# Attention and gate kernel on eight cores: first weight loads moved among the first rows of x, constants moved behind them

## The chip, the cores and the metric

The kernel runs on all 8 cores of one Trainium2 chip, each with its own rows of the sequence; the cores exchange nothing. The metric is the device time of the slowest core in microseconds, as the median of several runs.

## The reference

The input x has 8192 rows of 2048 features. The kernel must compute a layer norm, an attention block with a window of 1024 and soft-capped scores, and a gate from a binarized weight:

```python
xn = layernorm(x)                                  # per row, eps 1e-5
q, k, v = xn @ Wq.T, xn @ Wk.T, xn @ Wv.T          # 16 heads of 128
scores = 30 * tanh(q @ k.T / sqrt(128) / 30)
p = softmax(where((j <= i) & (i - j < 1024), scores, -inf))
s = (p @ v) @ Wo.T
bw = where(weight >= 0, 1, -1) * mean(abs(weight), axis=1)
g = silu(xn @ bw.T + bias)
out = x + s * g
```

## The kernel before

Each core takes a slab of 2048 rows: the 1024 rows before its own and its own 1024. Engine programs are written out by hand, one function for each engine, and meet only at semaphores; every engine does its instructions strictly in the order written.

The first stage brings in the slab as 16 tiles of 128 rows (1024 KB each, `xbuf`, a ring of six buffers, L148). SyncE issues the first six loads at once and each later one when GpSimd has normalized the tile six earlier (L147). The path of a tile t is: DVE takes its statistics (four `bn_stats` at L496, L499, L501); ScalarE makes the reciprocal deviation with a Ln and an Exp (`rstd`, L422 and L424); GpSimd makes the shift (L185) and the normalized bf16 tile `xn_tm` (L190); TensorE transposes it in 16 pieces (L273); ScalarE copies the result into `xn_fm` (`x_evict`, L429), the feature-major array that all projections read. ScalarE's program is `rstd(0)`, then `rstd(t+1)` and `x_evict(t)` by turns.

TensorE first transposes tiles 0 to 3. Then come 20 projection tiles of the first head pair, T = 0 to 19, with `x_transpose(4 + T)` behind each of the first twelve. T = 0 and 1 are of V (L291, 32 matmuls each) and wait for the load of Wv; T = 2 is the first of K (L281) and waits for the load of Wk; T = 16 is the first that needs Wq:

```python
if T == 0:
    e.wait_ge(R["w_ld"][w_v(0) % NW], w_val(w_v(0)))
if T == 2:
    e.wait_ge(R["w_ld"][w_k(0) % NW], w_val(w_k(0)))
```

The weights are f32 in memory and are cast to bf16 by GpSimd's own DMAs as they are loaded (L181, 1024 KB written and twice that read; `wring`, a ring of five slots). GpSimd issues them between its tiles: Wv after tile 0, Wk after tile 2, Wq after tile 8, the next Wk and Wv after tiles 13 and 15. Four constants are loaded by ScalarE's queue ahead of everything (L415 to L418): `ident` for the transposes, `tri` for the masks, `meanm` for the gate's scales, and `vcol`, which marks the valid rows and is copied into column 128 of `v_aug` (L491) ahead of the statistics. TensorE (L260) and DVE (L489) both start with a wait for all four.

After the first head pair the kernel runs seven more (projections, scores, softmax, values), then the gate's product with the binarized weight, then the product with Wo and the final sum. TensorE's order there is fixed too.

Of the kernel before, what the change touches and what calls it, by code (L numbers as in the profile page):

```python
# [7 lines left out]
F32 = mybir.dt.float32  # L8
BF16 = mybir.dt.bfloat16
U8 = mybir.dt.uint8  # L10
AF = mybir.ActivationFunctionType
# [14 lines left out]
VP = 130  # L26

SEMS = (
    "const_ld", "x_st", "x_mv", "x_rstd", "x_nmr", "xn_done", "xtr_mm", "xev",
    "ones_set", "proj_mm", "ev_act", "ev_dve", "s_mm", "tanh_done", "exp_done", "mask_done",  # L30
    "pv_mm", "rc_done", "norm_done", "o_tr", "abs_acc", "sgn_done", "bias_half", "u_done",
    "th_done", "z_done", "out_done", "x_log",
)
SEM_RINGS = {"x_ld": NXB, "w_ld": NW, "bias_ld": 4, "xr_ld": 4, "y_st": 4}

# [1 line left out]
def build_nc():  # L37
    nc = bass.Bass("TRN2", target_bir_lowering=False)
# [4 lines left out]
    wv = nc.dram_tensor("wv", [8, 128, 16, 256], F32, kind="ExternalInput").ap()  # L43
# [5 lines left out]
    identh = nc.dram_tensor("identh", [128, 128], BF16, kind="ExternalInput").ap()  # L49
# [7 lines left out]
    v_aug = [nc.alloc_sbuf_tensor(f"v_aug{p}", [128, 16, 2, VP], BF16) for p in range(2)]  # L57
# [5 lines left out]
    ident = nc.alloc_sbuf_tensor("ident", [128, 128], BF16)  # L63
    meanm = nc.alloc_sbuf_tensor("meanm", [128, 128], F32)
    vcol_sb = nc.alloc_sbuf_tensor("vcol_sb", [128, 16, 1], BF16)
    stats = nc.alloc_sbuf_tensor("stats", [128, 2, 24], F32)
    mv = nc.alloc_sbuf_tensor("mv", [128, 16, 6], F32)
    acc = nc.alloc_sbuf_tensor("acc", [128, 2, 512], F32)
    alpha_b = nc.alloc_sbuf_tensor("alpha_b", [128, 512], F32)
    bias0 = nc.alloc_sbuf_tensor("bias0", [128, 512], F32)  # L70
# [42 lines left out]
    def w_v(g):  # L113
        return 3 * g + 1
# [13 lines left out]
    def w_tile(n):  # L128
        return wring[:, n % NW]
# [49 lines left out]
    def prog_gpsimd(e):  # L179
        def load(n, src):  # L180
            e.dma_start(out=w_tile(n), in_=src.rearrange("p a b -> p (a b)")).then_inc(R["w_ld"][n % NW], 16)  # L181

        for t in range(16):
            e.wait_ge(S["x_rstd"], t + 1)
            e.tensor_scalar(mv[:, t, 4:5], mv[:, t, 0:1], mv[:, t, 3:4], -1.0, ALU.mult, ALU.mult).then_inc(  # L185
                S["x_nmr"], 1)
            e.wait_ge(S["x_nmr"], t + 1)
            if t >= NXT:
                e.wait_ge(S["xtr_mm"], t - NXT + 1)
            e.tensor_scalar(xn_tm[:, t % NXT], xbuf[t % NXB][:], mv[:, t, 3:4], mv[:, t, 4:5],  # L190
                            ALU.mult, ALU.add).then_inc(S["xn_done"], 1)
            if t == 0:
                load(w_v(0), wv[0])
            if t == 2:
                load(w_k(0), wk[0])
            if t == 8:
                load(w_q(0), wq[0])
            if t == 13:
                load(w_k(1), wk[1])
            if t == 15:  # L200
                load(w_v(1), wv[1])
        e.wait_ge(S["proj_mm"], 16)
        load(w_q(1), wq[1])
        load(w_k(2), wk[2])
        e.wait_ge(S["proj_mm"], 20)
        load(w_v(2), wv[2])
        for g in range(1, NG):
            e.wait_ge(S["proj_mm"], 20 * g + 8)
            if g == 7:
                load(w_f(1, 0), wf[1, :, 0:8])  # L210
            else:
                load(w_q(g + 1), wq[g + 1])
            e.wait_ge(S["proj_mm"], 20 * g + 16)
            if g == 7:
                load(w_f(1, 1), wf[1, :, 8:16])
            elif g == 6:
                load(w_f(0, 0), wf[0, :, 0:8])
            else:
                load(w_k(g + 2), wk[g + 2])
            e.wait_ge(S["proj_mm"], 20 * g + 20)  # L220
            if g == 7:
                load(w_f(2, 0), wf[2, :, 0:8])
            elif g == 6:
                load(w_f(0, 1), wf[0, :, 8:16])
            else:
                load(w_v(g + 2), wv[g + 2])
        e.wait_ge(R["bias_ld"][0], 16)
        e.tensor_scalar(bias_of(0), bias_of(0), 0.5, 0.0, ALU.mult, ALU.add).then_inc(S["bias_half"], 1)
        for ob in range(4):
            e.wait_ge(S["bias_half"], ob + 1)  # L230
            for tc in range(8):
                n = 8 * ob + tc
                e.wait_ge(S["ev_dve"], T_ffn(ob, 1 + tc) - 19)
                e.tensor_tensor(ubuf[:, n % 2], ubuf[:, n % 2], bias_of(ob), ALU.add).then_inc(S["u_done"], 1)  # L234
                if ob < 3 and tc == 4:
                    e.wait_ge(R["bias_ld"][ob + 1], 16)
                    e.tensor_scalar(bias_of(ob + 1), bias_of(ob + 1), 0.5, 0.0, ALU.mult, ALU.add).then_inc(
                        S["bias_half"], 1)

            e.wait_ge(S["proj_mm"], T_ffn(ob, 8) + 1)  # L240
            if ob == 0:
                load(w_f(2, 1), wf[2, :, 8:16])
                load(w_f(3, 0), wf[3, :, 0:8])
            elif ob == 1:
                load(w_f(3, 1), wf[3, :, 8:16])
                load(w_o(0, 0), wo[0, :, 0:8])
            elif ob == 2:
                load(w_o(0, 1), wo[0, :, 8:16])
                load(w_o(1, 0), wo[1, :, 0:8])
            else:  # L250
                load(w_o(1, 1), wo[1, :, 8:16])
                load(w_o(2, 0), wo[2, :, 0:8])
        e.wait_ge(S["proj_mm"], T_out(7) + 1)
        load(w_o(2, 1), wo[2, :, 8:16])
        load(w_o(3, 0), wo[3, :, 0:8])
        e.wait_ge(S["proj_mm"], T_out(15) + 1)
        load(w_o(3, 1), wo[3, :, 8:16])

    def prog_tensor(e):
        e.wait_ge(S["const_ld"], 16 * 4)  # L260

        def bank_free(T):
            if 2 <= T < 22:
# [76 lines left out]
        def attention(g, i):  # L340


            if i < 18:
                scores(g, i)
            for u in range(4):
                if i == L[u] + 2:
                    values(g, u)
# [20 lines left out]
        for g in range(1, NG):  # L368
            for t in range(20):
                T = 20 * g + t  # L370
                if t == 0:
                    e.wait_ge(R["w_ld"][w_k(g) % NW], w_val(w_k(g)))
                if t == 8:
                    e.wait_ge(R["w_ld"][w_v(g) % NW], w_val(w_v(g)))
                if t == 16:
                    e.wait_ge(R["w_ld"][w_q(g) % NW], w_val(w_q(g)))
                if t < 8:
                    k_tile(g, T, t // 4, t % 4)
                elif t < 16:
                    v_tile(g, T, t - 8)  # L380
                else:
                    q_tile(g, T, (t - 16) // 2, (t - 16) % 2)
                attention(g - 1, t)
        for ob in range(4):
            T = T_ffn(ob, 0)
            bank_free(T)
            e.wait_ge(S["abs_acc"], 8 * (ob + 1))
            for i in range(2):
                m = e.matmul(pr_ps[:, T % 2], meanm[:], acc[:, i], start=(i == 0), stop=(i == 1))  # L389
            m.then_inc(S["proj_mm"], 1)  # L390
            attention(7, 9 * ob)
            e.wait_ge(S["sgn_done"], 2 * (ob + 1))
            for tc in range(8):
                T = T_ffn(ob, 1 + tc)
                bank_free(T)
                for dk in range(16):
                    m = e.matmul(pr_ps[:, T % 2], xn_fm[:, dk, 1024 + tc * 128:1024 + tc * 128 + 128],  # L397
                                 w_half(w_f(ob, dk // 8))[:, dk % 8], start=(dk == 0), stop=(dk == 15))
                m.then_inc(S["proj_mm"], 1)
                attention(7, 9 * ob + 1 + tc)  # L400
# [11 lines left out]
            m.then_inc(S["proj_mm"], 1)  # L412

    def prog_scalar(e):
        e.dma_start(out=ident[:], in_=identh).then_inc(S["const_ld"], 16)  # L415
        e.dma_start(out=tri[:], in_=trih).then_inc(S["const_ld"], 16)
        e.dma_start(out=meanm[:], in_=meanh).then_inc(S["const_ld"], 16)
        e.dma_start(out=vcol_sb[:], in_=vcol).then_inc(S["const_ld"], 16)  # L418
# [67 lines left out]
        gate(31)  # L486

    def prog_vector(e):
        e.wait_ge(S["const_ld"], 16 * 4)  # L489
        for h in range(2):  # L490
            m = e.tensor_copy(v_aug[0][:, :, h, 128:129], vcol_sb[:])  # L491
        m.then_inc(S["ones_set"], 1)
        for t in range(16):
            e.wait_ge(R["x_ld"][t % NXB], 16 * (t // NXB + 1))
            for c in range(4):
                m = e.bn_stats(stats[:, t % 2, 6 * c:6 * c + 6], xbuf[t % NXB][:, 512 * c:512 * c + 512])  # L496
            m.then_inc(S["x_st"], 1)
            e.wait_ge(S["x_st"], 2 * t + 1)
            e.bn_aggr(mv[:, t, 0:2], stats[:, t % 2]).then_inc(S["x_st"], 1)  # L499
            e.wait_ge(S["x_st"], 2 * t + 2)  # L500
            e.tensor_scalar(mv[:, t, 5:6], mv[:, t, 1:2], EPS, None, ALU.add).then_inc(S["x_mv"], 1)  # L501

        e.wait_ge(S["xn_done"], 16)
        for h in range(2):
# [179 lines left out]
```

## Time and profile before

| | |
|---|---|
| median of 3 runs | 1000.18 us (999.07 to 1000.35) |
| profiled execution, its own time | 1002.25 us |
| its span, slowest core (core 7) | 1000.7 us |
| spans of all cores | 989.1 to 1000.7 us |
| TensorE busy | 939.5 us, 94% of the span |
| DVE / ScalarE / GpSimd busy | 364.8 / 361.9 / 111.2 us |
| first projection tile starts on core 7 | 46.45 us |

Times within the profile count from the first instruction of a core. "Idle before" is the time an engine stood still ahead of a row, and behind the arrow is what released it.

### The profile page before, as it was taken

Reading aid. Unit: us, or ns where it says so; the run is one execution under the profiler, and the core shown is the slowest. Engines: PE = TensorE matmul, PEld = TensorE weight load, DVE = VectorE, ACT = ScalarE, POOL = GpSimd, SP = SyncE. Lnnn points to the kernel's source line nnn. Section 1 sums busy time; section 2 is a strip of 40 time slices with the busy share of each in tenths; the row PEclk is TensorE's granted clock in tenths of the full one; section 3 lists DMA queues with packets and bytes.
Section 4 is the critical chain, followed back from the end, with each engine's and each line's share of the span. In section 5 each row is a group of like instructions: output and inputs, shape, how many; then the busy total and the mean of one; then the engine's idle time right before and its main releaser. Section 6 shows DMA issues by size and latency. Waiting matters only on the chain.

```text
span 1000.7 us, 16197 instructions; the slowest of 8 cores (989.1 to 1000.7 us)
## 1 busy us (share of the span) xinstructions
PE 939.5 (94%) x6416; PEld 573.0 (57%) x6416; DVE 364.8 (36%) x732; ACT 361.9 (36%) x406; POOL 111.2 (11%) x112
## 2 busy tenths in 40 slices
PE   0499999999999999999999999999998988989998
PEld 0376547855864875685586578558644543434343
DVE  1772012222232222222222222363268887332433
ACT  0466254434434443442544344344365621100000
POOL 0545000000000000000000000000033334400000
PEclk9999999999999999999999999999999999999899
DMA  8796542140222322204122220402244163298763
GB/s 257 162 298 142 90 80 48 23 79 11 44 49 48 54 48 49 41 13 77 20 54 48 48 48 12 90 6 48 49 80 64 37 122 52 33 175 171 179 201 127
DMA packets 35915, 81.96 MB, mean 82 GB/s; under 512 B 19712, under 2 KB 19968, under 8 KB 28672
## 3 DMA queue, kind: packets, MB, share of 16 engines
q0 software_dynamic: 5760, 41.95, 25.4%
q1 hardware_dynamic: 29504, 38.81, 13.5%
q8 instruction: 52, 0.85, 0.3%
q10 hardware_dynamic: 576, 0.17, 0.1%
q14 instruction: 23, 0.19, 0.1%
HBM read 110.27 MB, written 8.39 MB: 119 GB/s over the span
## 4 chain that ended last, share of the span: by engine, by line
PE 88%; DMA 7%; DVE 3%; issue 1%; POOL 0%; ACT 0%; ACTq 0%; DVEq 0%; SPq 0%; POOLq 0%
PE pr_ps L291 23%; PE pr_ps L281 22%; PE pr_ps L300 11%; PE pr_ps L397 10%; PE pr_ps L410 8%; PE o_ps L335 6%; PE s_ps L320 5%; DMA xr<-xs 3%; DMA vcol_sb<-vcol 2%; DMA wring<-wv 2%; PE s_ps L273 1%; PE s_ps L323 1%; DVE acc L517 1%; PE pr_ps L389 1%; DVE xn_fm L583 0%
## 5 line engine op out<-in xcount | busy, mean ns | idle before, releaser
L438 ACT ACTIVATE s_ps<-s_ps 128x1024 f32<-128x1024 f32 x144 | 145.2, 1008 | 343.3 <-PE s_ps L320 203.1
L291 PE MATMUL pr_ps<-wring,xn_fm 128*128 128x256 bf16 x2048 | 235.3, 274 | 5.3 <-DMA wring<-wv 5.3
L281 PE MATMUL pr_ps<-xn_fm,wring 128*128 128x512 bf16 x1024 | 231.3, 379 | 0.0
L291 PEld LDWEIGHTS pr_ps<-wring,xn_fm 128*128 128x128 bf16 x2048 | 200.2, 98 | 35.7 <-issue 5.5
L281 PEld LDWEIGHTS pr_ps<-xn_fm,wring 128*128 128x128 bf16 x1024 | 99.0, 98 | 111.5
L444 ACT ACTIVATE ebuf<-s_ps 128x1024 bf16<-128x1024 f32 x144 | 147.5, 1024 | 21.2 <-ACT s_ps L438 0.9
L410 PE MATMUL pr_ps<-wring,o_fm 128*128 128x512 bf16 x512 | 116.6, 392 | 8.1 <-DVE om L620 8.1
L397 PE MATMUL pr_ps<-wring,xn_fm 128*128 128x512 bf16 x512 | 114.2, 380 | 0.6 <-DVE wring L523 0.4
L300 PE MATMUL pr_ps<-xn_fm,wring 128*128 128x512 bf16 x512 | 114.1, 379 | 0.0
L565 DVE CAST k_fm<-pr_ps 128x512 bf16<-128x512 f32 x56 | 38.7, 692 | 178.5 <-PE pr_ps L281 178.5
L568 DVE CAST v_aug<-pr_ps 128x512 bf16<-128x512 f32 x56 | 38.7, 692 | 156.9 <-PE pr_ps L291 156.9
L410 PEld LDWEIGHTS pr_ps<-wring,o_fm 128*128 128x128 bf16 x512 | 51.2, 100 | 73.3 <-issue 16.5
L397 PEld LDWEIGHTS pr_ps<-wring,xn_fm 128*128 128x128 bf16 x512 | 49.9, 98 | 61.1 <-issue 3.6
L300 PEld LDWEIGHTS pr_ps<-xn_fm,wring 128*128 128x128 bf16 x512 | 49.8, 98 | 58.7
L320 PE MATMUL s_ps<-q_fm,k_fm 128*128 128x512 bf16 (+3 forms) x288 | 80.7, 344 | 0.0
L335 PEld LDWEIGHTS o_ps<-v_aug,ebuf 128*128 128x128 bf16 x1152 | 68.1, 97 | 6.6 <-issue 0.2
L335 PE MATMUL o_ps<-v_aug,ebuf 128*128 128x129 bf16 x1152 | 70.6, 219 | 0.0
L517 DVE TENSOR_REDUCE acc<-wring 128x128 f32<-128x1024 bf16 x32 | 61.3, 1914 | 0.0
L273 PE MATMUL s_ps<-ident,xn_tm 128*128 128x128 bf16 x256 | 20.1, 241 | 33.8 <-POOL xn_tm L190 30.3
L496 DVE BATCH_NORM_STATS2 stats<-xbuf 128x6 f32<-128x512 f32 x64 | 39.6, 681 | 20.3 <-DMA xbuf<-xs 20.2
L572 DVE CAST q_fm<-pr_ps 128x512 bf16<-128x512 f32 x28 | 19.4, 692 | 73.8 <-PE pr_ps L300 73.8
L234 POOL TENSOR_TENSOR ubuf<-ubuf,bias_sb 128x512 f32<-128x512 f32 x24 | 36.1, 1503 | 68.2 <-DVE ubuf L603 68.2
(43 smaller groups left out, 420.1 us busy)
## 6 DMA issues: line engine op xcount, KB each, us to landing
xbuf<-xs SPq DMA_DIRECT2D x16, 1024.0 KB, 15.2
wring<-wv POOLq DMA_DIRECT2D x8, 1024.0 KB, 9.9
wring<-wk POOLq DMA_DIRECT2D x8, 1024.0 KB, 9.9
wring<-wq POOLq DMA_DIRECT2D x8, 1024.0 KB, 9.8
wring<-wf POOLq DMA_DIRECT2D x8, 1024.0 KB, 10.2
wring<-wo POOLq DMA_DIRECT2D x8, 1024.0 KB, 14.7
xr<-xs SPq DMA_DIRECT2D x32, 256.0 KB, 5.8
y<-out_st SPq DMA_DIRECT2D x32, 256.0 KB, 3.4
```

The source lines that it names most:

```text
L281: m = e.matmul(pr_ps[:, T % 2], w[:, dk, oc * 128:oc * 128 + 128], xn_fm[:, dk, nb * 512:nb * 512 + 512], start=(dk == 0), stop=(dk == 15))
L291: m = e.matmul(pr_ps[:, T % 2, c * 256:c * 256 + 256], xn_fm[:, dk, rows:rows + 128], w[:, dk], start=(dk == 0), stop=(dk == 15))
L300: m = e.matmul(pr_ps[:, T % 2], w[:, dk, oc * 128:oc * 128 + 128], xn_fm[:, dk, 1024 + nb * 512:1024 + nb * 512 + 512], start=(dk == 0), s ...
L320: m = e.matmul(bank[:, 0:cut], k_fm[p][:, h, (kc + s) * 128:(kc + s + 1) * 128], q_fm[p][:, h, q0:q0 + cut], start=True, stop=True)
L335: m = e.matmul(o_ps[:, j, 0:129], ebuf[:, 9 * qB + slot_of(c), j * 128:j * 128 + 128], v_aug[p][:, 4 * qB + c, h, 0:129], start=(c == j), ...
L397: m = e.matmul(pr_ps[:, T % 2], xn_fm[:, dk, 1024 + tc * 128:1024 + tc * 128 + 128], w_half(w_f(ob, dk // 8))[:, dk % 8], start=(dk == 0), ...
L410: m = e.matmul(pr_ps[:, T % 2], o_fm[:, dk, tc * 128:tc * 128 + 128], w_half(w_o(ob, dk // 8))[:, dk % 8], start=(dk == 0), stop=(dk == 15))
L438: e.activation(s_ps[:, b:b + 2], s_ps[:, b:b + 2], AF.Tanh, scale=float(SCALE / CAP)).then_inc(S["tanh_done"], 1)
L444: e.activation(ebuf[:, 2 * k:2 * k + 2], s_ps[:, b:b + 2], AF.Exp, scale=float(CAP)).then_inc(S["exp_done"], 1)
L496: m = e.bn_stats(stats[:, t % 2, 6 * c:6 * c + 6], xbuf[t % NXB][:, 512 * c:512 * c + 512])
L517: e.tensor_reduce(acc[:, half, c0:c0 + 128], w, axis=AX.X, op=ALU.add, apply_absolute_value=True).then_inc(S["abs_acc"], 1)
L565: m = e.tensor_copy(k_fm[p][:, oc, nb * 512:nb * 512 + 512], pr_ps[:, T % 2])
```

## The change

The load of Wv becomes GpSimd's first instruction and waits only for the landing of the first tile of x. The load of Wk goes from behind tile 2 to behind tile 1, that of Wq from behind tile 8 to behind tile 10, and that of the next Wk from behind tile 13 to behind tile 14. ScalarE begins with a Ln on a scratch column that DVE sets, then issues `ident` alone, then waits for the landing of x tile 5 before it issues the other three constants. DVE's copies of `vcol` into `v_aug[0]` come after the statistics of all 16 tiles; TensorE waits for `ident` alone at its start and for the rest ahead of the gate's product.

```diff
+        e.wait_ge(R["x_ld"][0], 16)
+        load(w_v(0), wv[0])
         for t in range(16):
...
-            if t == 0:
-                load(w_v(0), wv[0])
-            if t == 2:
+            if t == 1:
                 load(w_k(0), wk[0])
-            if t == 8:
+            if t == 10:
                 load(w_q(0), wq[0])
-            if t == 13:
+            if t == 14:
                 load(w_k(1), wk[1])
...
     def prog_tensor(e):
-        e.wait_ge(S["const_ld"], 16 * 4)
+        e.wait_ge(S["ident_ld"], 16)
...
+        e.wait_ge(S["const_ld"], 16 * 3)
         for ob in range(4):
             T = T_ffn(ob, 0)
...
     def prog_scalar(e):
-        e.dma_start(out=ident[:], in_=identh).then_inc(S["const_ld"], 16)
+
+        e.wait_ge(S["warm_set"], 1)
+        e.activation(warm[:], warm[:], AF.Ln).then_inc(S["warmed"], 1)
+        e.dma_start(out=ident[:], in_=identh).then_inc(S["ident_ld"], 16)
+        e.wait_ge(R["x_ld"][5], 16)
         e.dma_start(out=tri[:], in_=trih).then_inc(S["const_ld"], 16)
         e.dma_start(out=meanm[:], in_=meanh).then_inc(S["const_ld"], 16)
         e.dma_start(out=vcol_sb[:], in_=vcol).then_inc(S["const_ld"], 16)
...
     def prog_vector(e):
-        e.wait_ge(S["const_ld"], 16 * 4)
-        for h in range(2):
-            m = e.tensor_copy(v_aug[0][:, :, h, 128:129], vcol_sb[:])
-        m.then_inc(S["ones_set"], 1)
+        e.memset(warm[:], 1.0).then_inc(S["warm_set"], 1)
         for t in range(16):
             e.wait_ge(R["x_ld"][t % NXB], 16 * (t // NXB + 1))
...
+        e.wait_ge(S["const_ld"], 16 * 3)
+        for h in range(2):
+            e.tensor_copy(v_aug[0][:, :, h, 128:129], vcol_sb[:])
```

ScalarE's queue at the start of the program, before the change (a row is one instruction, and the brackets hold the semaphore it waits for):

```order
L415 DMA ident<-identh 128x128
L416 DMA tri<-trih 128x256
L417 DMA meanm<-meanh 128x128
L418 DMA vcol_sb<-vcol 128x16
L422 ACTIVATE mv<-mv 128x1 [waits x_mv]
L424 ACTIVATE mv<-mv 128x1 [waits x_log]
```

The same place of ScalarE's queue in the changed kernel, where L429 and L431 are the Ln and the Exp of `rstd`:

```order
L420 ACTIVATE warm<-warm 128x1 [waits warm_set]
L421 DMA ident<-identh 128x128
L423 DMA tri<-trih 128x256 [waits x_ld5]
L424 DMA meanm<-meanh 128x128
L425 DMA vcol_sb<-vcol 128x16
L429 ACTIVATE mv<-mv 128x1 [waits x_mv]
L431 ACTIVATE mv<-mv 128x1 [waits x_log]
```

The first reciprocal deviation now stands behind a wait for x tile 5 and behind three issues.

GpSimd's queue behind its first constants, before the change (`xbuf_43` to `xbuf_46` are the buffers of tiles 0 to 3):

```order
L185 TENSOR_SCALAR mv<-mv 128x1 [waits x_rstd]
L190 TENSOR_SCALAR xn_tm<-xbuf_43,mv 128x2048 [waits x_nmr]
L181 DMA wring<-wv 128x4096
...
L190 TENSOR_SCALAR xn_tm<-xbuf_44,mv 128x2048 [waits x_nmr]
...
L190 TENSOR_SCALAR xn_tm<-xbuf_45,mv 128x2048 [waits x_nmr]
L181 DMA wring<-wk 128x4096
```

The same place of GpSimd's queue in the changed kernel, where L189 and L194 are the two instructions of a tile:

```order
L182 DMA wring<-wv 128x4096 [waits x_ld0]
L189 TENSOR_SCALAR mv<-mv 128x1 [waits x_rstd]
L194 TENSOR_SCALAR xn_tm<-xbuf_43,mv 128x2048 [waits x_nmr]
...
L194 TENSOR_SCALAR xn_tm<-xbuf_44,mv 128x2048 [waits x_nmr]
L182 DMA wring<-wk 128x4096
```

The Wv load stands ahead of every tile, and no weight load stands between tiles 0 and 1 any more.

## Rows read from the trace of the kernel before

**Rows 1.** Span and mean granted TensorE clock of two cores.

```profile
core 5: 999.1 us, clock 0.990
core 7: 1000.7 us, clock 0.991
```

**Rows 2.** Chain that ended last, core 7, start: start us, us, what.

```profile
2.46 18.44 DMA vcol_sb<-vcol
...
28.74 17.46 DMA wring<-wv
46.20 0.25 issue
```

**Rows 3.** Timeline, core 7, DVE, ScalarE, GpSimd: start us, us, instruction [idle before].

```profile
1.51 0.45 ACTq L416 DMA_DIRECT2D tri<-trih  x1
...
2.46 0.63 ACTq L418 DMA_DIRECT2D vcol_sb<-vcol  x1
21.00 0.28 DVE L491 COPY v_aug<-vcol_sb 128x16 bf16<-128x16 bf16 x2 [21.00 <-DMA vcol_sb<-vcol]
...
24.34 1.28 ACT L422 ACT_TABLE_LOAD   x1 [24.34 <-DVE mv L501]
25.63 0.20 ACT L422 ACTIVATE mv<-mv 128x1 f32<-128x1 f32 x1
...
26.75 2.05 POOL L190 TENSOR_SCALAR xn_tm<-xbuf,mv 128x2048 bf16<-128x2048 f32 x1 [0.18 <-POOL mv L185]
28.74 0.70 POOL L181 DMA_DIRECT2D wring<-wv  x1
29.93 2.05 POOL L190 TENSOR_SCALAR xn_tm<-xbuf,mv 128x2048 bf16<-128x2048 f32 x1 [0.17 <-POOL mv L185]
...
68.40 0.58 POOL L181 DMA_DIRECT2D wring<-wq  x1
```

**Rows 4.** Timeline, core 7, TensorE: transposes of tiles 0 and 3, first projections.

```profile
28.95 1.86 PE L273 MATMUL s_ps<-ident,xn_tm 128*128 128x128 bf16 x16 [28.95 <-POOL xn_tm L190]
...
39.32 1.87 PE L273 MATMUL s_ps<-ident,xn_tm 128*128 128x128 bf16 x16 [1.32 <-ACT xn_fm L429]
46.45 5.14 PE L291 MATMUL pr_ps<-wring,xn_fm 128*128 128x256 bf16 x32 [5.26 <-DMA wring<-wv]
...
52.32 3.66 PE L291 MATMUL pr_ps<-wring,xn_fm 128*128 128x256 bf16 x32
...
55.81 1.06 PE L273 MATMUL s_ps<-ident,xn_tm 128*128 128x128 bf16 x16
56.71 3.62 PE L281 MATMUL pr_ps<-xn_fm,wring 128*128 128x512 bf16 x16
```

**Rows 5.** Issues: KB each, us to landing; x tiles 0 and 5, Wv, Wk.

```profile
xbuf<-xs SPq DMA_DIRECT2D x1, 1024.0 KB, 6.6
xbuf<-xs SPq DMA_DIRECT2D x1, 1024.0 KB, 22.4
wring<-wv POOLq DMA_DIRECT2D x1, 1024.0 KB, 17.5
wring<-wk POOLq DMA_DIRECT2D x1, 1024.0 KB, 19.6
```

**Rows 6.** Queues, 2 to 26.1, then 32 to 56 us: packets, MB, share of 16 engines.

```profile
q1 hardware_dynamic: 864, 6.29, 79.8%
q10 hardware_dynamic: 576, 0.17, 3.7%
q0 software_dynamic: 288, 2.10, 54.8%
q1 hardware_dynamic: 435, 3.17, 46.0%
```

**Rows 7.** Stretches: from:to, us; busy PE, PEld, DVE, ACT, POOL; PEclk, DMA share, GB/s.

```profile
2.00:23.00 21.00, 0.00 (x0) 0.00 (x0) 2.00 (x6) 0.00 (x0) 0.00 (x0) 1.00 0.93 294
23.00:26.10 3.10, 0.00 (x0) 0.00 (x0) 2.89 (x8) 1.66 (x3) 0.00 (x0) 1.00 0.22 90
```

**Rows 8.** Queue q0 in its first microsecond of packets, 34 to 35 us.

```profile
q0 software_dynamic: 9, 0.07, 80.7%
```

More of the change, by code:

```diff
@@ L28 @@
 SEMS = (
-    "const_ld", "x_st", "x_mv", "x_rstd", "x_nmr", "xn_done", "xtr_mm", "xev",
+    "ident_ld", "const_ld", "x_st", "x_mv", "x_rstd", "x_nmr", "xn_done", "xtr_mm", "xev",
     "ones_set", "proj_mm", "ev_act", "ev_dve", "s_mm", "tanh_done", "exp_done", "mask_done",
     "pv_mm", "rc_done", "norm_done", "o_tr", "abs_acc", "sgn_done", "bias_half", "u_done",
-    "th_done", "z_done", "out_done", "x_log",
+    "th_done", "z_done", "out_done", "x_log", "warm_set", "warmed",
 )
@@ L67, in build_nc @@
     mv = nc.alloc_sbuf_tensor("mv", [128, 16, 6], F32)
+    warm = nc.alloc_sbuf_tensor("warm", [128, 1], F32)
     acc = nc.alloc_sbuf_tensor("acc", [128, 2, 512], F32)
```

## The prediction

> **What bounds the kernel now.** I read the cores first: core 7 ends last, core 5 follows 1.6 us behind [rows 1]. Then the chain that ended last. On core 7 it is TensorE almost to the end once the first projection tile (T = 0) has started at 46.45 us; ahead of that it holds two transfers, vcol (from 2.46 us) and Wv (28.74 to 46.20 us) [rows 2]. So the front of the kernel is a delay of 46.45 us, and everything behind follows TensorE's fixed order. A change to the front moves the end by what it moves T = 0, provided that TensorE does not run dry later.
>
> The timeline of the front shows two separate lateness. First, DVE's statistics wait for vcol until 21.0 us, and so the first Ln stands at 25.63 us, behind a table load of 1.28 us [rows 3]. Second, the four transposes that stand ahead of T = 0 are done at 39.32 + 1.87 = 41.2 us, and TensorE then stands still for 5.26 us until Wv has landed [rows 4]. The change aims at both: it takes vcol out of DVE's way and issues Wv early. The reader is to see what else ends there: the time at which the six first tiles of x are in. Tile 5 is issued at about 3.65 us on core 7 (the issues follow each other from 1.06 us) and takes 22.4 us [rows 5], so it lands at 26.1 us.
>
> **The change part by part.**
>
> Wv early. Tile 0 lands at 1.06 + 6.6 = 7.7 us [rows 5]. GpSimd has nothing else to do, so Wv is issued there instead of at 28.74 us. If it takes its 17.5 us again [rows 5] it lands at 25.2 us, long before the transposes can be done. The 5.26 us wait of TensorE for Wv goes away.
>
> What Wv costs the x tiles. Between 32 and 56 us two weight loads and x tiles filled the 16 DMA engines (54.8 + 46.0 = 101%) [rows 6]. Two weight loads took 0.548 x 24 = 13.15 us of all engines, 6.6 us each. Six x tiles took 0.798 x 24.1 = 19.2 us between 2 and 26.1 us, 3.2 us each, and the constants 0.9 us [rows 6]. Together that is 20.1 of 24.1 us, with 4.0 us unfilled, some at the start and more in the tail. Tile 5 is the last in x's queue, so it has nearly all other work ahead of it. With Wv among the tiles it lands at 2.0 + 19.2 + 6.6 + 0.2 (ident) = 28.0 us plus the unfilled time. Upper bound of that: 4.0 us as before, 32.0 us. Lower bound: Wv's packets fill the 7% that were free from 2 to 23 us [rows 7] (1.5 us), 30.5 us. I take 31.2 us, the middle, since q0's packets were seen only 5.3 us after their issue (34 against 28.74 us) [rows 3, 8] and so they miss the first third of the phase. Against 26.1 us that is 5.1 us later.
>
> The DMA page of the Trainium skill ("DMA: Bandwidth & Descriptors", section on bandwidth) gives 6.15 us for a 1 MB load of GpSimd's kind on a core whose neighbour is idle; an estimate by it puts tile 5 0.4 us earlier. The rows with all eight cores loading say 6.6 us, and the sum goes by them.
>
> The wait on ScalarE. This is the edit that decides. In the changed queue the first Ln of `rstd` stands behind the wait for tile 5 and behind the issues of tri, meanm and vcol (the order of ScalarE's queue shows it). Queued behind it: every rstd, so every normalized tile of GpSimd, every transpose, and also the next x loads, since tile 6 is issued only once tile 0 is normalized. DVE's early start therefore buys nothing at the front; its statistics of tiles 0 to 4 are simply done long before. The three issues took from 1.51 to 3.09 us, 1.6 us [rows 3]. The first Ln then starts at 31.2 + 0.1 + 1.6 = 32.9 us, against 25.63 us: 7.3 us later.
>
> The warm Ln. It takes the table load (1.28 us) ahead of time. Since the Ln is counted above from its own start at 25.63 us, and ScalarE waits for tile 5 anyway, this is hidden under that wait and is worth nothing more. Without that cover it would be worth 1.28 us.
>
> From the Ln to T = 0. Before, from 25.63 to 41.2 us, 15.55 us, through GpSimd, TensorE and ScalarE by turns. Wv's issue on GpSimd (0.70 us) stood between tiles 0 and 1 [rows 3] and delayed tile 1, whose eviction delays rstd(3) and so tile 3. Without it I count 0.6 us less; Wk's issue behind tile 1 falls where GpSimd waits for ScalarE in any case (rstd(2) is queued behind the eviction of tile 0). So 14.95 us: T = 0 can start at 32.9 + 14.95 = 47.9 us. Against 46.45 us it is 1.45 us later. Bounds, from tile 5's 30.5 and 32.0 us: 0.75 to 2.25 us later.
>
> T = 0 itself. Before, its 32 matmuls took 5.14 us after 5.26 us of idleness, and the next V tile 3.66 us [rows 4]. The transposes took 1.86 us and later 1.06 us [rows 4]. The granted clock reads 1.00 throughout (the level of 2.4 GHz), but these durations are nearly those of half pace, so TensorE was slow at first. In the changed kernel T = 0 follows the transposes with no gap. The gain lies between 0 and 5.14 - 3.66 = 1.5 us; I take 0.7, the middle, for the transposes before it are still separated by gaps (1.32 us ahead of the last one, before).
>
> "TensorE: Matmul & The Clock Gate" in the Trainium skill (What's actually happening) says that the engine idles at its lower clock and that activity releases it. Taken at its strongest, T = 0 would run at full pace at once and the estimate would be 0.8 us lower; the durations of the transposes agree with a slow start, and no row of before shows a T = 0 without a gap.
>
> Wk. It is issued when tile 1 is normalized: before that was at 29.93 + 2.05 = 31.98 us, now 7.3 later and 0.67 earlier, 38.6 us. It needs 5.3 us until its packets start and 6.6 us at a share of 55 to 80% [rows 6, 8], 8 to 12 us, so it lands at 52 to 56 us. T = 2 wants it 10.3 us after T = 0 starts (46.45 to 56.71 before) [rows 4], at 58.2 us. Covered by 2 to 6 us. If it took the 19.6 us of before [rows 5], where it was queued behind Wv, it would land at 58.2 us, just on the edge.
>
> The rest. Wq behind tile 10 is issued two tiles later than before (68.4 us [rows 3]), some 10 us with the shift, and is wanted at T = 16, fourteen tiles of some 4 us behind T = 2; even 20 us of transfer ends before that. The next Wk and Wv are wanted only behind Wq's tiles, and Wk moves by one tile. The copies of vcol into v_aug stand behind the statistics of tile 15, where DVE has nothing else but its two like copies into the other v_aug. The constants from ScalarE's queue at 31.3 us meet an empty DMA, since tile 6 is not issued before 36 us. All at nothing.
>
> The sum: +5.1 (tile 5) and +1.7 (wake and issues) on a first Ln that did not wait for tile 5 but stood at 25.63 us (0.5 us ahead of that landing), thus +7.3; -0.6 (Wv's issue gone); -5.26 (wait for Wv gone, 46.45 against 41.2); -0.7 (pace of T = 0). Together +0.7 us, bounds -0.75 and +2.25. The profiled execution took 1002.25 us with a span of 1000.7; the median of the runs is 1000.18 us. On the median this gives 1000.9 us. Core 5 begins T = 0 only 0.5 us earlier and ends 1.6 us before core 7, so it does not overtake. The core that ends first, at 989.1 us, has 11.6 us to spare.
>
> **The rivals.**
>
> A, faster: Wv does not hold up tile 5 much. For it: 4.0 us of engine time were unfilled, and q0 starts slowly. Against: 101% of the engines were taken whenever both queues ran. If tile 5 lands at 26 us, T = 0 starts at 42.7 us and the time is near 995.7; it decides (over 0.2%, 2 us) once tile 5 lands before about 28.5 us with T = 0 at my middle pace.
>
> B, slower by Wk: TensorE stands at T = 2. For it: the edge above. Price: each microsecond of lateness is one of the end; with 19.6 us and T = 0 at the early bound, 1 us, with 23 us, 4 us: 1002 to 1005.
>
> C, slower by the wait on ScalarE: tile 5 lands at 33 us or later because one of the 16 engines lags, as in the tail from 23 to 26.1 us (22% busy before) [rows 7]. Then T = 0 starts after 49.7 us: 1002.5 to 1004.
>
> D, the change does what its words say: T = 0 follows DVE's early start. That needs the first Ln not to be held by tile 5, which the queue's order excludes. T = 0 would then start at best behind Wv's landing at 25.2 us, 21 us earlier: 979 us.
>
> **How the numbers follow.** The forecast 0.55, A 0.17, B 0.08, C 0.18, D 0.02. 0.2%, or 2 us, is about what a measurement of this kernel tells from no change. The forecast lies mostly within it, with a corner above; A is faster in most of its part, B and C mostly slower. Faster 0.20, same 0.50, slower 0.30. The likeliest case's own range is 999.4 to 1002.4 us; for 8 in 10 it reaches toward A and into B and C: 997.0 to 1004.0 us.
>
> **What would show it.** In the profile of the changed kernel: Wv issued near 8 us and landed by 26; the statistics of tile 0 on DVE near 8 us; tri issued at 30.5 to 32 us, with the wait before it ending at x tile 5; the first Ln 1.6 us behind; T = 0 at 47 to 48.5 us straight behind the transposes, in 3.7 to 5.1 us; no idle ahead of T = 2. Wrong if tri is issued before 28.5 us (A), or if T = 2 waits for Wk (B).

## The result

| | before | changed |
|---|---|---|
| median of 5 runs each | 999.28 us (999.02 to 1000.35) | 1004.30 us (1002.46 to 1005.53) |
| ratio, 95% interval | | 1.0046 (1.0031 to 1.0060) |
| both again, on one other chip: median | 998.18 us | 999.38 us |
| ratio there, 95% interval (11 runs against 27) | | 1.0015 (1.0004 to 1.0026) |
| there, mean over the eight cores | 991.0 us | 993.7 us |

The changed kernel is slower, by 0.15 to 0.46%: 5.0 us in the first comparison and 1.2 us in the repetition. I forecast 1000.9 us, +0.7 us, with "the same" as the likeliest word. The first median lies 0.3 us above the end of my range; the repetition lies inside it. Runs in which the cores of one die were slowed are left out of all ratios and means here, though not of the medians, which leaves 5 of 9 runs for the version without the wait for tile 5.

The front of the changed kernel, core 7. First the chain that ended last (start us, us, what):

```profile
4.27 26.60 DMA xbuf<-xs
30.91 0.03 issue
30.94 0.33 ACTq L423
...
32.34 0.21 ACT mv L429
...
33.46 2.06 POOL xn_tm L194
```

x tile 5 is now on the chain, in the place of vcol and Wv [rows 2]: it lands at 30.9 us, in place of 26.1, and the first Ln follows at 32.34 us, in place of 25.63 [rows 3]. Then the timeline of GpSimd and DVE, rows that answer to [rows 3], and that of TensorE, for [rows 4]:

```profile
9.45 2.47 DVE L500 BATCH_NORM_STATS2 stats<-xbuf 128x6 f32<-128x512 f32 x4 [8.26 <-DMA xbuf<-xs]
...
9.96 0.67 POOL L182 DMA_DIRECT2D wring<-wv  x1 [9.26 <-DMA xbuf<-xs]
33.03 0.25 POOL L189 TENSOR_SCALAR mv<-mv 128x1 f32<-128x1 f32 x1 [22.40 <-ACT mv L431]
...
35.65 1.87 PE L275 MATMUL s_ps<-ident,xn_tm 128*128 128x128 bf16 x16 [35.65 <-POOL xn_tm L194]
...
45.30 1.87 PE L275 MATMUL s_ps<-ident,xn_tm 128*128 128x128 bf16 x16 [0.59 <-POOL xn_tm L194]
46.96 3.78 PE L293 MATMUL pr_ps<-wring,xn_fm 128*128 128x256 bf16 x32
...
55.85 3.62 PE L283 MATMUL pr_ps<-xn_fm,wring 128*128 128x512 bf16 x16
```

The shares of the DMA queues between 2 and 31 us on core 7 (packets, MB, share of the 16 engines; q1 carries x, q0 the weights) tell what the engines spent on each:

```profile
q1 hardware_dynamic: 864, 6.29, 70.6%
q0 software_dynamic: 144, 1.05, 21.1%
```

Wv took 0.211 x 29 = 6.1 us of all engines, and the six x tiles 0.706 x 29 = 20.5 us. On the eight cores of two executions Wv's share gives 6.1 to 6.4 us.

DVE starts its statistics 11.7 us earlier than before (21.16 us there) and nobody takes them: GpSimd stands still for 22.40 us between Wv's issue and the first normalization. T = 0 starts at 46.96 us, directly behind the transposes, and takes 3.78 us in place of 5.14. T = 2 starts at 55.85 us. That is 0.86 us earlier than before on this core, and yet its span is longer. So the front of core 7 does not explain the time. The cores do (span, mean granted clock):

```profile
core 0: 991.0 us, clock 0.995
core 1: 995.2 us, clock 0.993
...
core 5: 1000.4 us, clock 0.990
...
core 7: 1002.0 us, clock 0.988
```

The next table has, for one execution each, the start of T = 2 and that of the first score matmul (which follows T = 20, and from which on TensorE runs almost without a gap), read from the timeline of each core:

```
core                       0      1      2      3      4      5      6      7    mean
before   T = 2          55.8   51.0   57.0   51.5   54.8   56.8   54.7   56.7   54.8
changed  T = 2          54.6   56.0   56.3   55.5   57.0   56.5   56.0   55.9   56.0
before   first scores  130.8  125.9  131.8  126.5  129.6  131.8  129.7  131.7  129.7
changed  first scores  129.6  130.9  131.0  130.5  131.8  131.5  131.0  130.8  130.9
```

Before, cores 1 and 3 had a head start of 5 us over their neighbours. In the changed kernel all eight leave the front within 2.2 us of each other, and in the mean 1.2 us later.

From the first scores to the end, core 7 took 1002.0 - 130.8 = 871.2 us and core 0 took 991.0 - 129.6 = 861.4 us, for the same work. The stretches show where that lies; the last three numbers of a row are the granted clock, the DMA share and GB/s. First core 7:

```profile
130.00:640.00 510.00, 510.00 (x3832) 337.19 (x3831) 129.07 (x359) 220.84 (x217) 9.50 (x18) 1.00 0.29 44
640.00:1003.00 363.00, 340.89 (x1871) 174.46 (x1869) 189.29 (x274) 92.94 (x104) 60.49 (x50) 0.97 0.46 96
```

And core 0:

```profile
640.00:1003.00 363.00, 332.37 (x1866) 171.51 (x1863) 188.45 (x272) 92.86 (x104) 60.52 (x50) 0.99 0.43 95
```

The eight cores differ only behind 640 us, where TensorE has short idle times: a granted clock of 0.97 against 0.99 over 363 us is, as an estimate, some 7 us, and TensorE was busy for 340.89 us in place of 332.37.

The same place shows how core 7 lost the 0.86 us that it had gained. These are the first two groups of f32 matmuls for the gate's scales, and the stretch behind the second of them, before the change:

```profile
764.27 1.96 PE L389 MATMUL pr_ps<-acc,meanm 128*128 128x512 f32 x4 [3.00 <-DVE acc L517]
...
805.15 1.96 PE L389 MATMUL pr_ps<-acc,meanm 128*128 128x512 f32 x4 [3.00 <-DVE acc L517]
...
805.00:843.00 38.00, 34.00 (x172) 16.03 (x172) 32.22 (x40) 5.13 (x9) 15.84 (x12) 0.98 0.49 84
```

And in the changed kernel:

```profile
763.42 3.20 PE L392 MATMUL pr_ps<-acc,meanm 128*128 128x512 f32 x4 [3.00 <-DVE acc L524]
...
805.68 3.75 PE L392 MATMUL pr_ps<-acc,meanm 128*128 128x512 f32 x4 [3.00 <-DVE acc L524]
...
805.00:843.00 38.00, 34.66 (x168) 16.14 (x168) 29.91 (x38) 5.04 (x8) 14.77 (x12) 0.90 0.50 80
```

Core 7 was 0.85 us ahead at the first of them and 0.53 us behind at the second. The work and the idle time of 3.00 us are the same; what differs is the pace behind it, with a granted clock of 0.90 against 0.98. Why one execution meets the lower of the two levels (1.2 and 2.4 GHz) there and another does not is open.

Which core is hit changes from run to run. In 11 further runs of the changed kernel the slowest was core 7 five times, core 5 twice and four others once; the span of one and the same core varies with a standard deviation of 2 to 4 us. The time of the kernel is the largest of eight such draws, each on top of that core's front. The draws are not quite even: over both comparisons core 7 was the slowest in 8 of 16 runs, its mean 2.5 to 3.2 us above that of all cores. This too is open.

### The profile page after: what moved, and what is told of

Same layout as the page of the kernel before. It is cut to its first block, busy times and chain, and to the rows that moved or that the text cites. A ratio compares the mean times of both kernels' runs of the same rounds, so it can differ in the third digit from the quotient of the medians.

```text
span 1002.0 us, 16203 instructions; the slowest of 8 cores (991.0 to 1002.0 us)
## 1 busy us (share of the span) xinstructions
PE 941.1 (94%) x6416; PEld 574.0 (57%) x6416; DVE 364.9 (36%) x733; ACT 361.9 (36%) x407; POOL 111.4 (11%) x112
## 4 chain that ended last, share of the span: by engine, by line
PE 90%; DMA 6%; DVE 1%; issue 1%; POOL 1%; SPq 0%; ACT 0%; ACTq 0%; DVEq 0%; POOLq 0%
PE pr_ps L293 22%; PE pr_ps L283 22%; PE pr_ps L400 11%; PE pr_ps L302 11%; PE pr_ps L413 8%; PE o_ps L337 7%; PE s_ps L322 5%; DMA xr<-xs 3%; DMA xbuf<-xs 3%; PE s_ps L275 1%; PE pr_ps L392 1%; PE s_ps L325 1%; POOL xn_tm L194 1%; DVE acc L524 1%; DVE om L627 0%
## 5 line engine op out<-in xcount | busy, mean ns | idle before, releaser
L413 PE MATMUL pr_ps<-wring,o_fm 128*128 128x512 bf16 x512 | 114.4, 387 | 7.5 <-DVE om L627 7.5
L482 ACT ACTIVATE tbuf<-ubuf 128x512 f32<-128x512 f32 x32 | 20.1, 630 | 68.2 <-POOL ubuf L236 67.9
```

The source lines that it names most:

```text
L413: m = e.matmul(pr_ps[:, T % 2], o_fm[:, dk, tc * 128:tc * 128 + 128], w_half(w_o(ob, dk // 8))[:, dk % 8], start=(dk == 0), stop=(dk == 15))
```

## The experiments

In all of them I read two measures beside the ratio: the mean over the eight cores, which is not drawn by chance as the slowest is, and the first scores of each core in the profiled execution.

**The kernel before again** (no edit).

> The kernel before, unchanged, to have the span of each of the eight cores in five runs. In one execution of each kernel the first score matmul (start of T = 20) stood at 125.9 to 131.8 us before and at 129.6 to 131.8 us in the changed kernel, so only cores 1, 3, 4 and 6 had lost time at the front, the slowest core none, and yet the median rose by 5 us. Theory 1 (lost head starts): what follows T = 20 takes a time that differs by some us from core to core and run to run; the late cores of before decide alone, and in the changed kernel any of eight can. Then the mean over the cores here is some 2 us below the 996.6 us of the changed kernel, cores 1 and 3 are the fastest in every run, near 990 us, and the slowest is always one of the late starters 0, 2, 5, 7. Theory 2 (the stage behind the front got slower on every core, by the placement of its loads): the mean over the cores is 5 us below, 991 to 992 us, and late starters are 4 to 5 us faster than in the changed kernel too.

Measured 999.10 us, ratio to the kernel before 1.0009 (0.9993 to 1.0025): no difference, as it must be. Mean over cores 991.0 us (10 runs). Cores 1 and 3 were not the fastest: core 0 was, with 982.5 us in the profiled execution, and its T = 0 began at 37.55 us, while core 1 began at 44.77. Core 0, then core 1:

```profile
37.55 4.95 PE L291 MATMUL pr_ps<-wring,xn_fm 128*128 128x256 bf16 x32 [0.44 <-DMA wring<-wv]
```

```profile
44.77 6.42 PE L291 MATMUL pr_ps<-wring,xn_fm 128*128 128x256 bf16 x32 [4.86 <-DMA wring<-wv]
```

So the head start is real but not tied to a core; the slowest was core 1 in 3 of 10 runs, cores 0 and 3 in 2 each. Of the expectation, theory 1's part on fixed cores fell. The mean of 991.0 us stood nearer to theory 2's number than to theory 1's, against 996.6 us of the changed kernel in the first comparison; but those two were not measured on the same chip.

**Wv early alone** on the kernel before.

```diff
+        e.wait_ge(R["x_ld"][0], 16)
+        load(w_v(0), wv[0])
...
-            if t == 0:
-                load(w_v(0), wv[0])
```

> One part alone on the kernel before: the load of Wv is issued when x tile 0 has landed; the constants still come first and DVE still waits for them. Wv's packets run among the x tiles and the constants, so vcol lands some 4 us later, near 25 us, and the first Ln stands near 29.5 us. TensorE then need not wait for Wv: T = 0 near 44 us on every core, 2 us earlier than before on core 7, 3 us later on cores 1 and 3. Theory 1: cores start alike, so the slowest of eight is drawn from all, 999 to 1002 us. If instead the end follows core 7's start alone: 997 us.

Measured 1001.76 us, ratio 1.0035 (1.0020 to 1.0050), mean over cores 994.5 us, 3.5 more than the unchanged kernel. Core 7:

```profile
25.77 0.28 DVE L491 COPY v_aug<-vcol_sb 128x16 bf16<-128x16 bf16 x2 [25.77 <-DMA vcol_sb<-vcol]
...
29.11 1.28 ACT L422 ACT_TABLE_LOAD   x1 [29.11 <-DVE mv L501]
30.41 0.20 ACT L422 ACTIVATE mv<-mv 128x1 f32<-128x1 f32 x1
```

vcol landed 4.8 us later than in [rows 3] and the first Ln moved by as much. T = 0 stood at 43.2 to 46.7 us and no longer waited for Wv; the first scores stood at 130.5 us in the mean, 1.9 later than in the run above and 0.8 later than in the first profile of the kernel before. Wv's early load alone is a loss: it delays what the first Ln waits for. The time lies where theory 1 had it (999 to 1002 us).

**Without ScalarE's wait for tile 5.**

```diff
-        e.wait_ge(R["x_ld"][5], 16)
-        e.dma_start(out=tri[:], in_=trih).then_inc(S["const_ld"], 16)
-        e.dma_start(out=meanm[:], in_=meanh).then_inc(S["const_ld"], 16)
-        e.dma_start(out=vcol_sb[:], in_=vcol).then_inc(S["const_ld"], 16)
...
         for t in range(4):
             rstd(t + 1)
             x_evict(t)
+        e.dma_start(out=tri[:], in_=trih).then_inc(S["const_ld"], 16)
+        e.dma_start(out=meanm[:], in_=meanh).then_inc(S["const_ld"], 16)
+        e.dma_start(out=vcol_sb[:], in_=vcol).then_inc(S["const_ld"], 16)
```

> The changed kernel without ScalarE's wait for x tile 5: tri, meanm and vcol are issued by ScalarE behind the first four evictions. The first Ln stands near 13 us in place of 32.3, T = 0 waits for tile 3 of x (landed at 25.3 us in the changed kernel, later here since Wk is issued earlier) and starts at 34 to 38 us on every core. If the front is passed on to the end, 9 to 13 us less than the changed kernel: 991 to 995 us. If the data of tiles 4 to 15 come too late for TensorE, gaps appear between T = 0 and T = 12 and half of the gain is lost, 996 to 999 us.

Measured 992.99 us, ratio to the kernel before 0.9931 (0.9908 to 0.9954), mean over cores 985.0 us, 6.0 less than before on that chip. T = 0 at 34.1 to 36.5 us, as expected. The wait, together with the three issues that stood behind it and now come after four tiles, is worth some 9 us of mean time between this kernel and the changed one, the low end of what I had expected.

**The same, and Wv behind tile 0.**

```diff
-        e.wait_ge(R["x_ld"][0], 16)
-        load(w_v(0), wv[0])
...
+            if t == 0:
+                load(w_v(0), wv[0])
             if t == 1:
                 load(w_k(0), wk[0])
```

> As the previous run, but Wv is issued behind the normalization of tile 0, as in the kernel before (near 15 us in place of 10). Tells what the early place of Wv is worth once nothing waits for tile 5: if the DMA engines are full anyway, only the order of landings changes and T = 0 waits for Wv near 33 to 36 us: same as the previous run within 2 us. If Wv's 5 us matter in full, T = 0 is 4 to 5 us later than there.

990.87 us, ratio 0.9933 (0.9911 to 0.9956), mean over cores 984.2 us: the same end as the previous run. T = 0 came at 27.8 to 30.2 us, 6 us earlier than there in the mean, against my expectation. About half of the gain was given back before T = 2 (43.3 against 46.5 us in the mean), and at the end 0.8 us were left, which is within the noise. Core 7, TensorE with one row of DVE:

```profile
29.29 6.12 PE L293 MATMUL pr_ps<-wring,xn_fm 128*128 128x256 bf16 x32 [2.33 <-DMA wring<-wv]
...
35.33 2.47 DVE L499 BATCH_NORM_STATS2 stats<-xbuf 128x6 f32<-128x512 f32 x4 [6.59 <-DMA xbuf<-xs]
...
36.14 3.66 PE L293 MATMUL pr_ps<-wring,xn_fm 128*128 128x256 bf16 x32
42.39 1.05 PE L275 MATMUL s_ps<-ident,xn_tm 128*128 128x128 bf16 x16 [2.60 <-POOL xn_tm L192]
43.28 3.62 PE L283 MATMUL pr_ps<-xn_fm,wring 128*128 128x512 bf16 x16
```

TensorE waits 2.60 us for the normalized tile 5, which landed only at 35.33 us: the DMA engines of this core were 98 to 100% busy from 20 to 43 us. This is one of four versions that beat both kernels.

**The changed kernel again** (no edit).

> The changed kernel, unchanged, for the spans of all cores beside the kernel before on one chip. So far the mean over cores was 991.0 us for the kernel before (10 runs) and 996.6 us for the changed kernel (5 runs, of another day), while the front moved T = 20 from a mean of 128.6 to 129.7 us to 130.9 us, by 1.2 to 2.3 us. Theory 1 (only the front, and chance for the rest): mean over cores 2 us above the kernel before, 993 us, and the slowest core 2 us above. Theory 3 (cores that leave the front together collide later: Wv early alone had a front 1.9 us later and a mean 3.5 us higher): mean 994 to 996 us, slowest core 4 to 5 us above before.

Ratio to the kernel before on the same chip 1.0015 (1.0004 to 1.0026), medians 999.38 and 998.18 us. Mean over cores 993.7 against 991.0 us, +2.8 us (standard errors 0.23 and 0.16). Mean of the slowest core 998.2 against 996.4 us, +1.8. First scores at 130.1 us or later on all cores but one (129.8), mean 130.5. The mean lies between theory 1's 993 us and theory 3's 994 to 996; at the slowest core theory 1's +2 is met, and theory 3's 4 to 5 us are not.

**Both kernels without 28 of the 32 loads of xr.** They leave out the rows of x that the last sum needs, so their output is wrong. In the first only this edit, in the second on top of the change:

```diff
-                if n >= 4:
-                    e.wait_ge(S["out_done"], n - 3)
-                e.dma_start(out=xr[:, n % 4], in_=xs[1024 + tc * 128:1024 + tc * 128 + 128,
-                                                    ob * 512:ob * 512 + 512]).then_inc(R["xr_ld"][n % 4], 16)
+                if n < 4:
+                    e.dma_start(out=xr[:, n % 4], in_=xs[1024 + tc * 128:1024 + tc * 128 + 128,
+                                                        ob * 512:ob * 512 + 512]).then_inc(R["xr_ld"][n % 4], 16)
...
-            e.wait_ge(R["xr_ld"][n % 4], 16 * (n // 4 + 1))
+            e.wait_ge(R["xr_ld"][n % 4], 16)
```

> The kernel before with 28 of the 32 loads of xr in the last stage left out: the first four stay and are used again, so the output is that of wrong rows of x and the stage is free of those transfers. In the chains two of them took 17 us each and TensorE stood still at two places for 4.6 us in the mean over cores, with stretches of lower granted clock behind. Expected: those two idle places are gone and the mean over cores is 5 to 8 us lower. To be compared with the same edit on the changed kernel.

> The changed kernel with the same 28 loads of xr left out. Theory 3, with the collision in the last stage's transfers (xr against Wo, on eight cores at once): the difference to the previous run shrinks to that of the front, 1.2 to 2.3 us in the mean over cores, from 3.5 to 5. Theory 3 with the collision elsewhere (Wf loads, power, the granted clock): the difference stays at 3.5 to 5 us. Theory 1: the difference is 1.2 to 2.3 us with and without xr.

Means over cores 987.5 us (5 runs, standard error 0.5) and 990.1 us (10 runs, 0.14), 994.20 and 996.29 us at the slowest core. The loads cost the kernels 3.5 and 3.7 us, less than expected, and the difference between them stays: +2.5 us without (standard error 0.5), +2.8 us with them (0.3). So a collision in the last stage's transfers is not what makes most of the loss; a share of up to 1 us is not excluded. In this pair the first scores stood at 128.7 and 130.9 us in the mean, so 2.2 of the 2.5 us were there at the end of the front. Without these loads core 7 was never the slowest in 10 runs.

**Wv behind tile 0, with the wait kept.**

```diff
-        e.wait_ge(R["x_ld"][0], 16)
-        load(w_v(0), wv[0])
...
+            if t == 0:
+                load(w_v(0), wv[0])
```

> The changed kernel with Wv's load behind the normalization of tile 0, as before, and the wait for x tile 5 kept. Tile 5 then lands near 25 to 26 us, as before, the first Ln stands near 27.5 us in place of 32.3, Wv is issued near 30.5 us and lands near 48: T = 0 near 48 us, 1 us later than in the changed kernel, with a cold TensorE again: T = 20 at 132 to 133 us. So the early Wv moves the x tiles by 5 us and gives that back, and without it the wait costs 1 to 2 us against the kernel before; a time 1 to 2 us above the changed kernel.

999.51 us, ratio 1.0015 (1.0002 to 1.0028), mean over cores 992.4 us, 1.3 less than the changed kernel and not more. Core 7:

```profile
25.02 0.34 ACTq L423 DMA_DIRECT2D tri<-trih  x1
...
26.41 0.20 ACT L429 ACTIVATE mv<-mv 128x1 f32<-128x1 f32 x1 [23.64 <-DVE mv L505]
...
29.53 0.70 POOL L182 DMA_DIRECT2D wring<-wv  x1
```

tri is issued at 25.02 us in place of 30.94: the early Wv costs tile 5 of this core 5.9 us. In the mean over the cores tri went from 30.0 (the changed kernel on the same chip) to 24.1 us. Core 7 then began T = 0 at 46.51 us behind a wait for Wv and took 6.47 us for it; but cores 0, 5 and 6 had their head starts back (T = 0 at 41.9 to 42.4 us), which my expectation, made from core 7, left out.

**Wk behind tile 2** on the version without the wait and with Wv behind tile 0.

```diff
-            if t == 1:
+            if t == 2:
                 load(w_k(0), wk[0])
```

> The best version so far (no wait for x tile 5, Wv behind tile 0), with Wk issued behind tile 2 in place of tile 1, some 4 us later. There T = 0 stood at 29.7 us and T = 2 at 42.9 to 44.2 us, 13.5 us later where 8.8 us of work lie between; TensorE stood still for tile 5 of x, which Wv and Wk hold up. If tile 5 is what is late, T = 2 comes 1 to 3 us earlier and so does the end, 987 to 990 us; if Wk itself then becomes late, T = 2 waits for it and nothing is gained.

991.25 us, ratio 0.9930 (0.9905 to 0.9955), mean over cores 983.6 us: no measurable gain on 984.2. T = 2 stood at 41.5 to 46.5 us, earlier on some cores and later on others.

**Waiting for tile 3 in place of tile 5.**

```diff
-        e.wait_ge(R["x_ld"][5], 16)
+        e.wait_ge(R["x_ld"][3], 16)
```

> The changed kernel with ScalarE waiting for x tile 3 in place of tile 5. Tile 3 landed at 25.3 us on core 7, 5.6 us ahead of tile 5. If the wait sets the front, the first Ln follows it: tri near 25.3 us, the first Ln near 26.7 us in place of 32.3, T = 0 near 41.4 us on every core in place of 47, T = 20 at 125 to 126 us, and mean and slowest core 4 to 6 us below the changed kernel, 993.5 to 995.5 us. If something else sets T = 0, it moves by less.

994.27 us, ratio 0.9962 (0.9947 to 0.9978), mean over cores 988.4 us, 5.3 less than the changed kernel on its own chip. Core 1, ScalarE and TensorE:

```profile
25.19 0.33 ACTq L423 DMA_DIRECT2D tri<-trih  x1
...
26.90 0.20 ACT L429 ACTIVATE mv<-mv 128x1 f32<-128x1 f32 x1 [24.12 <-issue]
...
41.53 3.71 PE L293 MATMUL pr_ps<-wring,xn_fm 128*128 128x256 bf16 x32
```

T = 0 at 40.1 to 41.8 us, first scores at 124.9 to 126.5 us. Against the mean of three executions of the changed kernel (the one without xr among them), one digit in one wait moves tri by 5.7 us, T = 0 by 5.4 and the first scores by 5.2; the mean end moves by 5.3. This shows that the wait on ScalarE sets the front and that the front is passed on in full.

**Without the Ln on the scratch column.**

```diff
-        e.wait_ge(S["warm_set"], 1)
-        e.activation(warm[:], warm[:], AF.Ln).then_inc(S["warmed"], 1)
```

> The changed kernel without the Ln on the scratch column at ScalarE's start. The table load (1.28 us) then stands ahead of the first Ln of a tile, behind the wait for tile 5 and the three issues: the first Ln 1.28 us later, near 33.6 us, and T = 0 and T = 20 1.3 us later. If the load is taken while ScalarE waits, nothing moves. The end moves by 0 to 1.3 us.

1002.77 us, ratio 1.0037 (1.0020 to 1.0054), mean over cores 996.5 us, 2.7 more than the changed kernel (another chip). Core 6, ScalarE:

```profile
30.93 0.45 ACTq L423 DMA_DIRECT2D vcol_sb<-vcol  x1
31.47 1.28 ACT L427 ACT_TABLE_LOAD   x1 [31.47 <-DVE mv L503]
32.77 0.20 ACT L427 ACTIVATE mv<-mv 128x1 f32<-128x1 f32 x1
```

ScalarE's idle time does not take the table load; it stands behind the three issues. T = 0 came at 47.1 to 48.6 us and the first scores at 132.5 us in the mean, 2.0 later than in the changed kernel again. T = 0 is 1.3 us later than the mean of the changed kernel's three executions (46.3 us), which is the table load; the rest of the 2.7 us is not explained.

Front and end of all versions together, means over the cores in us (the front from one profiled execution each, the end from all runs kept; three chips, on which the kernel before had means of 990.6 to 991.0 us):

```
version                            first scores    end    difference
before, again                             128.6   991.0   862.4
Wv early alone                            130.5   994.5   864.0
no wait for tile 5                        121.2*  985.0   863.8
no wait, Wv behind tile 0                 119.4   984.2   864.8
changed, again                            130.5   993.7   863.2
changed, Wv behind tile 0                 129.9   992.4   862.5
no wait, Wk behind tile 2                 120.4   983.6   863.2
changed, wait for tile 3                  125.6   988.4   862.8
changed, without the scratch Ln           132.5   996.5   864.0
* six cores; cores 4 and 5 got there 15 to 17 us later in that execution, at a granted clock of 0.81
```

Over 13 us of front the difference stays within 2.4 us. The front decides the mean end. For the change itself, which moved the front by 2 us, that scatter is as large as the effect.

## Why the prediction was right or wrong

What bounds the kernel: right for the mean over the cores, as the table above shows, and TensorE did not run dry in the front of the changed kernel. It was not right for one core in one execution: core 7 began T = 2 0.86 us earlier than before and ended 1.3 us later.

Wv's price for the x tiles: right in its mechanism, and a little too small. Tile 5 landed at 30.9 us on core 7, forecast 31.2; with Wv late it landed at 25.0 (tri's issue), so the price is 5.9 us, where I had 5.1 against 26.1. The terms were off both ways: Wv took 6.1 us of the engines and not 6.6, the x tiles 20.5 us and not 19.2, and less time stayed unfilled than the 3.2 us that I took. Tile 0 landed at 9.4 us and not at 7.7, and Wv took 15.4 us and not 17.5; it landed at 25.4, forecast 25.2, since the two errors cancel. The 6.15 us for such a load, of "DMA: Bandwidth & Descriptors" in the Trainium skill (section on bandwidth), is met by the 6.1 us here, with all eight cores loading.

The wait on ScalarE: right in its mechanism, and shown by moving it to tile 3. The three issues and the wake took 1.4 us and not 1.7: the first Ln came at 32.34 us, forecast 32.9. From there to T = 0 it took 14.6 us, forecast 14.95. T = 0 came at 46.96 us, forecast 47.9, just below my bounds of 47.2 to 48.7.

The pace of T = 0: under-sized. I took 0.7 us, between 0 and 1.5. From T = 0 to T = 2 core 7 needed 10.3 us before and 8.9 in the changed kernel, a gain of 1.4; the eight cores needed 10.9 us in the mean before and 9.3 in the changed kernel, a gain of 1.6 (1.2 to 1.6 over its three executions). It differs by core: core 0 needed 8.8 us, core 4 10.5, though both came straight from their transposes. T = 0 itself took 3.66 to 5.21 us in that execution. "TensorE: Matmul & The Clock Gate" in the Trainium skill (What's actually happening: activity releases the lower clock) came nearer on core 7, whose 3.78 us are nearly the full pace. Over the eight cores of three executions T = 0 took 4.3 us in the mean, close to the 4.4 us of my middle; the gain is larger than mine because the other cores had needed 5.3 to 6.6 us before, and not core 7's 5.14.

The warm Ln: the changed kernel's first Ln of a tile stood without a table load before it, as I had it, but to call the load "hidden under that wait" was muddled. Taken away, the Ln on the scratch column costs its 1.28 us, since the load then stands behind the wait and the issues. The forecast's number included it, because I counted from the Ln and not from the load.

Wk, Wq and the rest at nothing: right, no wait for a weight before T = 20 was seen on core 7. But I had Wk covered by 2 to 6 us, and the margin there was thin: issued at 37.91 us and 17.1 us on its way, it landed at 55.0 us, 0.8 us ahead of T = 2.

The step that failed is the one from core 7 to the kernel: that core 5 "does not overtake" and that "the core that ends first, at 989.1 us, has 11.6 us to spare". On core 7 alone the sum came out 1.6 us too high (-0.86 us at T = 2, forecast +0.7), and the kernel's time came out too low. That the repetition lies within 0.5 us of the forecast's +0.7 is in part luck, since these two errors offset each other. I read spans of one execution as properties of the cores. The runs show that up to 7 us of a core's front (37.6 against 44.8 us in a pair) and some 10 us of its late stages change from run to run and core to core. What counts is each core's front together with a draw. The changed kernel took away the head starts: all cores wait for the last of six tiles, and the mean front went from 128.6 to 129.7 us (three profiled executions of the front of before) to 130.5 to 130.9 (three of the changed kernel). That is 1.8 us; the mean end moved by 2.8 (+2.5 without xr) and the slowest core by 1.8. A forecast of +0.7 from core 7 should have been one of +2 from all eight.

Not settled: the remaining 1 us of the mean, which is within what single profiled executions of the front leave open; and why the first comparison gave +0.46% and the repetition +0.15%. The chips and the days differ, and so perhaps does how often the late stages meet the lower clock; no run tells.

## What to carry to other kernels

A wait at the head of an in-order queue belongs to everything behind it: here a wait meant only to hold back three constants held back the first normalized tile, and the DMA that was started early to help the same stage made that wait 6 us longer. Neither of the two edits gained anything alone (+3.5 us in the mean for the early Wv, +1.4 for the wait with Wv behind tile 0); the gain of starting DVE early came (0.7%) once the constants were issued behind the first tiles with no wait at all. And when the metric is the slowest of several cores, read the front of all of them, in more than one execution, before saying whose time counts.

## What I had not expected of the hardware

Cores 0 and 1, 2 and 3, 4 and 5, 6 and 7 behave as pairs when all load at once: with the same program one of a pair can be far ahead (T = 0 at 37.6 against 44.8, 40.4 against 45.3, 40.8 against 45.6 us), and another execution gives the lead to the other one. With the wait on ScalarE and Wv early, so that T = 0 did not wait for a transfer issued late, the eight lay within 1.1 to 1.7 us (five executions of four versions); with Wv early alone, within 3.5 us. And 16 transposes ahead of T = 0 took mostly 1.86 us, against 1.06 later, with the granted clock shown as 1.00, so the profile's clock did not show the slow start that the durations do.
